# Scan stage: the third pair of channel blocks goes through the second side bank of PSUM, beside the second pair

## The edit

In PLAN, both halves of the third pair's projection move up two slots, and both halves of the second pair's convolution move back two: x 2 is in slots 10 and 11, conv 1 in 12 and 13 (before, conv 1 in 10 and 11 and x 2 in 12 and 13). The third pair's projection and convolution use the back bank in all batches but the first, whose front already alternates between both. The waits for a free bank now count within each bank.

```diff
-        10: [("conv_first", 1)], 11: [("conv", 1)], 12: [("x_first", 2)],
-        13: [("dt", 5), ("x", 2), ("y", 2)], 14: [("conv_first", 2)], 15: [("conv", 2)],
+        10: [("x_first", 2)], 11: [("x", 2)], 12: [("conv_first", 1)],
+        13: [("dt", 5), ("conv", 1), ("y", 2)], 14: [("conv_first", 2)], 15: [("conv", 2)],
...
+    BACK = [("x", 2), ("conv", 2)]
+
     def side_bank(b, task):
         first = isinstance(b, int) and b == 0
-        return back_bank if first and FRONT[task] % 2 == 1 else front_bank
+        if first:
+            return back_bank if FRONT[task] % 2 == 1 else front_bank
+        return back_bank if task in BACK else front_bank
...
                 wait(pe, front_read, max(FRONT[task] - 1, min(FRONT[task], TC)))
+            elif task == BACK[0]:
+                wait(pe, out_read, (b - 2) * TC + 1)
+                pe.sem_inc(pace, 1)
             else:
-                wait(pe, front_read, b * NF + FRONT[task])
+                same = [n for other, n in FRONT.items() if n < FRONT[task] and (other in BACK) == (task in BACK)]
+                wait(pe, front_read, b * NF + (max(same) + 1 if same else 0))
...
                 wait(pe, out_read, b * TC + k)
+                if k == 1 and (not isinstance(b, int) or b + 2 < BATCHES):
+                    pe.wait_ge(front_read, (b + 2) * NF + FRONT[BACK[1]] + 1)
```

## What the kernel has to compute

```python
proj = hidden_states @ in_proj_w
x, z = jnp.split(proj, 2, axis=-1)          # then transposed to (batch, channel, token)
xc = conv_b[None, :, None]
for k in range(K):                          # K = 4 taps
    xc = xc + conv_w[None, :, k:k + 1] * xp[:, :, k:k + Lq]
xc = jax.nn.silu(xc)
ssm_p = jnp.einsum('bdl,ed->ble', xc, x_proj_w)
dt_r, Bm, Cm = ...                          # rmsnorm of three parts of ssm_p
dt = jax.nn.softplus(jnp.einsum('blr,dr->bdl', dt_r, dt_proj_w) + dt_bias[None, :, None])
A = -jnp.exp(A_log)
# per token: h = exp(dt * A) * h + dt * B * x ;  y = sum over the 16 states of h * C
y = (ys + D_param[None, :, None] * xc) * jax.nn.silu(z)
return jnp.einsum('bdl,hd->blh', y, out_proj_w)
```

## Baseline

| | |
|---|---|
| time, median of 3 runs | 1842.06 us (1841.38 to 1842.11) |
| profiled execution | 1841.4 us, span 1839.7 us |
| TensorE busy | 1669.6 us (91%) |
| VectorE busy | 1495.0 us (81%) |
| ScalarE busy | 967.9 us (53%) |
| GpSimd busy | 891.6 us (48%) |
| scan stage, each 125 us from 800 to 1550 us | TensorE 120 to 122 us, VectorE 117 us, ScalarE 89 to 93 us, GpSimd 90 to 93 us |
| TensorE's convolutions (L1425) | 109.7 us busy, 14.6 us idle ahead of them, for ScalarE's copies (L1209) |

### Its profile

How to read it: one execution, slowest core, us unless ns; L and a number is a source line. 1 busy time by engine, 2 the same in 40 slices (tenths; PEclk the granted TensorE clock), 3 DMA queues, 4 the chain that set the end, 5 groups by cost and what they waited for, 6 DMA issues and landing times. The chain is left out here.

```text
span 1839.7 us, 21453 instructions
## 1 busy us (share of the span) xinstructions
PE 1669.6 (91%) x6226; PEld 1113.6 (61%) x6226; DVE 1495.0 (81%) x2229; ACT 967.9 (53%) x1986; POOL 891.6 (48%) x692
## 2 busy tenths in 40 slices
PE   8999999999988769989999999999899999665896
PEld 4454454454446458767777687687687777443742
DVE  4778877877854389999998998998998999993545
ACT  3234343343333368677777686786786786550300
POOL 1111211211220268777777777777677777780111
PEclk9999999999989789999999999999999999997889
DMA  8001001000010310300302102103003003002101
GB/s 310 23 12 35 18 18 35 18 18 29 12 34 7 110 57 1 115 1 11 117 1 77 52 1 93 35 1 117 12 1 127 1 1 116 1 1 100 63 29 63
DMA packets 40004, 85.95 MB, mean 47 GB/s; under 512 B 8337, under 2 KB 9617, under 8 KB 39889
## 3 DMA queue, kind: packets, MB, share of 16 engines
q1 hardware_dynamic: 39888, 84.60, 13.4%
HBM read 71.75 MB, written 12.85 MB: 46 GB/s over the span
## 5 line engine op out<-in xcount | busy, mean ns | idle before, releaser
L1101 POOL TENSOR_TENSOR c_state<-c_dtx,c_B_all 128x1024 f32<-128x1024 f32 x256 | 602.3, 2358 | 135.0 <-PE c_y L1378 133.0
L1294 DVE TENSOR_TENSOR_SCAN c_decay<-c_decay,c_state 128x1024 f32<-128x1024 f32 x256 | 586.4, 2290 | 26.5 <-DVE c_x_res L1356 6.0
L1378 PE MATMUL c_y<-c_state,c_ident 128*128 128x256 f32 x2048 | 501.4, 389 | 58.7 <-DVE c_state L1296 56.7
L1174 ACT ACTIVATE c_decay<-c_dt,c_A_neg 128x256 f32<-128x256 f32 x1024 | 426.6, 463 | 217.7 <-DVE c_state L1296 208.7
L1378 PEld LDWEIGHTS c_y<-c_state,c_ident 128*128 128x128 f32 x2048 | 392.3, 194 | 151.7 <-DVE c_state L1296 66.2
L1296 DVE TENSOR_TENSOR c_state<-c_decay,c_C_all 128x1024 f32<-128x1024 f32 x256 | 313.4, 1224 | 8.8
L1410 PE MATMUL c_front<-c_xnT,c_in_proj 128*128 128x256 f32 x992 | 245.1, 393 | 9.5 <-ACT c_z L1233 4.7
L1410 PEld LDWEIGHTS c_front<-c_xnT,c_in_proj 128*128 128x128 f32 x992 | 188.2, 194 | 53.4 <-issue 19.9
L692 PE MATMUL a_down_bank<-a_w_down,a_actT 128*128 128x512 f32 x352 | 160.5, 605 | 4.7 <-ACT a_actT L603 4.7
L650 PE MATMUL a_mm<-a_w_up,a_xnT 128*128 128x512 f32 (+1 forms) x384 | 155.1, 554 | 0.0
L650 PE MATMUL a_mm<-a_w_gate,a_xnT 128*128 128x512 f32 (+1 forms) x384 | 152.2, 553 | 2.0 <-ACT a_xnT L550 2.0
(11 more groups left out here) (250 smaller groups left out, 1845.2 us busy)
## 6 DMA issues: line engine op xcount, KB each, us to landing
c_B_all<-bc_rows SPq DMA_DIRECT2D x32, 512.0 KB, 7.4
c_C_all<-bc_rows SPq DMA_DIRECT2D x32, 512.0 KB, 8.2
a_x_in<-x SPq DMA_DIRECT2D x16, 256.0 KB, 2.7
c_in_proj<-in_proj SPq DMA_DIRECT2D x2, 2048.0 KB, 15.4
a_x_res<-x SPq DMA_DIRECT2D x16, 256.0 KB, 2.7
x_after_router<-a_x_out SPq DMA_DIRECT2D x16, 256.0 KB, 2.1
c_x_in<-x_after_router SPq DMA_DIRECT2D x8, 512.0 KB, 4.2
c_x_res<-x_after_router SPq DMA_DIRECT2D x8, 512.0 KB, 3.6
```

Source lines behind the costliest of these rows:

```text
L1101: X.tensor_tensor(state[:, g, :].rearrange("p (n l) -> p n l", n=GN), a, B_all[:, parity, g * GN:(g + 1) * GN, :], ALU.mult).then_inc(inpu ...
L1174: last = A.activation(decay[g % 2][:, n, :], dt[:, j % 2, :], ACT.Exp, scale=A_neg[:, j, g * GN + n:g * GN + n + 1])
L1294: V.tensor_tensor_scan(hidden, hidden, state[:, g, :], 0.0, ALU.mult, ALU.add).then_inc(scanned, 1)
L1378: last = T_.matmul(y_bank[j % 2][:, 0:L], ident[:], state[:, g, n * L:(n + 1) * L], start=(g == 0 and n == 0), stop=(g == G - 1 and n == G ...
```

## Expected

TensorE was taken to set the pace from first convolution to reduction, VectorE elsewhere. 1842 - 1.5 (convolution waits) - 1 (first front) + 1.5 (unabsorbed parts) gave about 1841; predicted 1841.5 us, range 1836 to 1849.

## On the chip

The kernel needs nearly the same time, 0.35% more.

The changed kernel takes 1847.09 us (median of 6 runs, 1846.58 to 1849.64), against 1841.72 us for the kernel before in the same comparison (6 runs, 1836.94 to 1842.73). The ratio is 1.0035, with a 95% interval from 1.0022 to 1.0048: slower by about 6 us (5.4 by the two medians). The profiled execution has a span of 1844.7 us, against 1839.7 us before.

What follows compares the result with a forecast made beforehand.

Steps and rivals of the forecast that it cites:

- The step that failed: Scan, from slot 17 to the reduction: VectorE ends its late slot near 1230.3, TensorE takes it at 1231.58, so no delay.
- the later slots keep the same lead: Scan slots after VectorE's late one: VectorE stays as far ahead of TensorE as before, so TensorE isn't delayed.
- The stall of VectorE behind the late decay: Scan, decay after slot 14's added silu: ends near 1226.8, wanted at 1224.65; VectorE stalls about 2.1 us in seven batches.
- That the batch absorbs it: At the reduction of B and C: VectorE's wait of 3.26 us shrinks to about 1; 1 to 2 us allowed overall.
- The second pair's 0.76 us: Wait ahead of the second pair's convolution, 0.76 us in two of seven batches: goes away, about 1.5 us saved.
- The 1 us in the first batch's front: First batch's front, beside the MLP: one wait for a copy may shrink by about 1 us.
- The strongest way to the slower side: Scan: TensorE's lead is used up, 2.1 us come through in all seven batches, 15 us more, 1857 us; slower 0.23.

## Afterwards

### Why the prediction was wrong, though the time lay in its range

The prediction was 1841.5 us, no change, and the kernel became slower by 0.35%, about 6 us. That the time lay in the range is owed to the width of the range: none of the terms that were added up was a wait of this kind.

**The main cause.** The new order puts the second pair's silu with its two table loads (3.4 us of ScalarE) behind a softplus in the same slot. Everything behind them in ScalarE's queue is late. The next decay is, and VectorE stalls 1.8 us in each of seven batches; that stall by itself costs nothing that the runs can show. The copy that TensorE's fourth convolution reads is late as well, and this costs the time: TensorE waits 1.79 us there in five of the seven batches, where it hadn't waited. With only that copy moved ahead of a softplus the kernel took 1839.54 us (ratio to before 0.9994, 0.9977 to 1.0011), while VectorE's stalls stayed at 15.8 us. With only the softplus moved one slot earlier it took 1839.68 us (ratio 0.9995). With the second bank and its waits but the old order it took 1841.05 us (ratio 1.0001), so the bank isn't the cause.

**The step that failed.** "TensorE isn't delayed, the reduction ends when it did." It was argued that VectorE would end its late slot before TensorE takes it up, and that "the later slots keep the same lead". For TensorE's sums over the states that held, but only just: in the last six of the batches they had no new wait in that stretch but for one of 0.16 us. The 1.3 us that were to be left (1230.3 to 1231.58) were read from a batch in which TensorE ran at the lower clock and came late. In the one such batch of the changed kernel 1.27 us were left. In the others, at the full clock, VectorE ended the slot 0.05 to 0.09 us ahead of TensorE's sum (1367.60 and 1367.68 in one of them).

The argument followed only that direct way, and left out ScalarE's own queue. Behind the late decays stand, for slot 18, the decay of slot 20 (1.67 us, and it waits for VectorE to end slot 18), the softplus (about 1.9 us with its gaps), and the copy that TensorE convolves from. The trace of the kernel before had the slack of that copy in it, about 0.65 us (it started at 1236.20 and the convolution at 1237.58, of which 0.73 us is needed), against about 3 us by which the next decay was to be late. ScalarE's gaps on the way there, 1.05, 0.59 and 0.53 us in that batch, could take up only a part of that. In the changed kernel ScalarE had no gap from the first of the added loads (1358.90) to 1370.74, then waited 0.75 us for VectorE. By these rows about 1.0 us of TensorE's 1.79 us came from ScalarE's queue alone and 0.75 us by way of VectorE's stall; this is an estimate, and no run parts the two.

**The stall of VectorE behind the late decay** was right in place and near in size: 2.1 us were forecast in each of seven batches, and the traces have 1.74 to 2.02 us. The list of VectorE's waits for the decay grew from 4.6 to 15.6 us, less than 7 x 1.8, since smaller waits in neighbouring slots went.

**That the batch absorbs it** is right as a mechanism, and was shown with the copy moved ahead: VectorE's wait at the reduction, 3.26 us in the kernel before, was 0.79 to 1.76 us in six batches, and the time didn't rise. In the changed kernel it was 2.69 us, since TensorE was late too.

**The second pair's 0.76 us** in two batches were saved, as forecast. The loss of 1.79 us a batch is larger.

**The 1 us in the first batch's front** isn't shown. From one row of VectorE in the router stage (568.96 us in the kernel before) to the first scan (643.49), the changed kernel took 73.45 us against 74.53 before, but the kernel with the bank alone, in the old order, took 73.65, and the one with the softplus one slot earlier, in the new order, 74.53.

**The strongest way to the slower side**, 15 us for all seven stalls coming through, had the right direction and the wrong link. What came through is TensorE's wait for a copy, not VectorE's for the decay. From the first batch's reduction to the last one's, six batches, the time grew by 778.91 - 772.84 = 6.1 us.

The Trainium skill, page "ScalarE: Activation LUTs", section "What ACT_TABLE_LOAD costs", gives about 1283 ns for a load. The traces agree: 1.28 us in every row. The section adds a drain of about 1380 ns for every switch to a different set. No such gap is in these rows: the load of 1358.90 began 0.23 us after the work before it, and the silu began at 1360.19, 0.01 us after that load had ended. An estimate from the page's 2.66 us a switch would be 5.3 us for the two switches of a silu; here the two with the silu between them took 3.4 us, and the measurement decides.

### What to carry to other kernels

When a delay is said to be absorbed, follow it down the queue of the engine that got the extra work, and through every engine that waits for the one that stalls, not only through the bottleneck's own wait: here VectorE had 3.26 us to lose, but a copy on ScalarE, in the same queue as the added work and two entries behind a wait for VectorE, had only about 0.65. Read slack from more than one batch: VectorE was 3.4 us ahead of TensorE in the batch that was read, and 3.0 us in one at the full clock. In an in-order queue, put what the bottleneck waits for (a copy out of a bank) ahead of what has time (a softplus for later slots). And when tasks are moved to give one engine more room, look up what they now share a slot with on the engine that serves them.

### What the runs showed of the hardware

The wait of 2.22 us ahead of the first convolution was followed by a lower granted clock in some batches and by the full clock in others, at the same length of wait. The stretches of 5 us behind it in the kernel before (stretch, length, busy time of TensorE, its weight loads, VectorE, ScalarE, GpSimd, then granted clock, DMA share, GB/s):

```profile
804.60:809.60 5.00, 4.97 (x23) 4.41 (x24) 4.57 (x4) 3.92 (x10) 4.38 (x4) 1.00 0.00 0
933.10:938.10 5.00, 4.97 (x15) 4.10 (x16) 4.22 (x4) 3.91 (x10) 3.18 (x3) 0.66 0.00 0
...
1191.90:1196.90 5.00, 4.99 (x15) 4.12 (x16) 4.44 (x4) 3.92 (x10) 3.19 (x3) 0.66 0.00 0
```

The same stretches of the changed kernel:

```profile
936.70:941.70 5.00, 4.92 (x23) 4.36 (x24) 4.22 (x4) 3.91 (x10) 4.34 (x5) 1.00 0.00 0
...
1198.30:1203.30 5.00, 4.97 (x15) 4.16 (x16) 4.44 (x4) 3.91 (x10) 3.18 (x3) 0.66 0.00 0
```

A mean of 0.66 means that the clock stood at 1.2 GHz for about two thirds of the stretch and at 2.4 GHz for the rest. In the last of the batches before, the granted clock was 1.00 in the wait and in the first microsecond of the convolution behind it (1451.20 to 1452.20), 0.50 from 1453.20 to 1455.20, and 0.99 from 1456.00 to 1458.00. The lower clock came in four of six batches before and in one of six after. It made the way from the first convolution to the reduction 0.5 us longer in the kernel before (65.19 against 64.66, though the full-clock batch had an extra wait of 0.76 us; without that wait the difference would be 1.3 us). What decides which batches it falls on stays open. It isn't the cause of the loss, and being rarer in the changed kernel it hid a part of it: from the first convolution to the reduction, the changed kernel took 65.77 us against 64.66 in batches at the full clock, and 66.11 against 65.19 in those with the lower one.
